# Two layers of attention and expert feed-forward: the shared block's low parts, the small norm operations and some early work placed elsewhere

### What is the reference?

```python
def layer0_ffn(x):                        # 1024 tokens, C = 256, 64 experts of 32 rows, top 6
    y_s, g_s = split(x @ w_shared_up)     # 64 + 64 columns: the shared block
    shared = (silu(g_s) * y_s) @ w_shared_down
    w = top6(sigmoid(x @ w_gate)) / their sum, and at most 128 tokens per expert
    return shared + sum over experts of w_e * (silu(x @ gate_e) * (x @ value_e)) @ w_down_e

x = x + tanh(g_xattn[0]) * causal_convolution(ctx (x) ctx, taps, D) contracted with layernorm(x)
x = x + tanh(g_ffn[0])   * layer0_ffn(layernorm(x))
x = x + tanh(g_xattn[1]) * wkv(k=layernorm(x), v=ctx)
x = x + tanh(g_ffn[1])   * layer1_ffn(layernorm(x))     # 8 experts, top 2, and a shared block
```

### What does the change do?

Group 0 of steps 0 to 3: VectorE writes the 64 low rows below the 64 high rows of the same tile, the shared down weights are stored twice, one set below the other, and two matmuls with 128 rows a sequence take the place of three with 64 (the low by low product is added by this). GpSimd leaves that low part. The epsilon and the sign of the layernorms go from VectorE to GpSimd, except for the first four sequences of q. q's second half is turned at unit 12, not 10. The loads of layer 1's first weights and of two context tiles go from step 0 to step 1, two weight splits go three groups later, the fifth split of layer 0's weights goes behind the first step's exponential, the first two recurrences' `yT` goes ahead of a down product, and one running count goes from step 0 to step 1.

```diff
-Q_TURN = (1, 10)
+Q_TURN = (1, 12)
-SPLIT_AT = {(1, 1): 0, (1, 3): 1, (1, 7): 2, ...
+SPLIT_AT = {(1, 4): 0, (1, 6): 1, (1, 7): 2, ...
     # sync
-                    if n == 0 and g == TURNED_AT:
+                    if n == 1 and g == 1:
                         sp.wait_ge(x1_ok, NPAIR)
-                        for i in range(EARLY1):
-                            part = slice(i * UPG, (i + 1) * UPG)
-                            sp.dma_start(w1_raw[:, part], w1[:, part]).then_inc(w1_in[i], 16)
-                        values(0)
-                        values(1)
+                    if n == 1 and g <= EARLY1:
+                        part = slice((g - 1) * UPG, g * UPG)
+                        sp.dma_start(w1_raw[:, part], w1[:, part]).then_inc(w1_in[g - 1], 16)
+                    if n == 1 and EARLY1 < g <= EARLY1 + 2:
+                        values(g - EARLY1 - 1)
     # GpSimd
             def rstd_q(p):
-                pool.wait_ge(qvar_ok, 2 * (min(p, len(Q_PIECES) - 1) + 1))
+                i = min(p, len(Q_PIECES) - 1)
+                if i < 2:
+                    pool.wait_ge(qvar_ok, 2 * (i + 1))
+                else:
+                    pool.wait_ge(qstep, 2 * B)
+                    pool.tensor_scalar(veq[:, at], mvq[:, at, 1], LN_EPS, None, ALU.add).then_inc(qvar_ok, 1)
+                    pool.tensor_scalar(negmq[:, at], mvq[:, at, 0], -1.0, None, ALU.mult).then_inc(qvar_ok, 1)
+                    pool.wait_ge(qvar_ok, 2 * (p + 1))
             def rstd(n):                       # rstd2 in the same way
+                pool.wait_ge(ln_step, 4 * (n + 1))
+                pool.tensor_scalar(ve[:], mv[:, :, 1], LN_EPS, None, ALU.add).then_inc(var_ok, 1)
+                if n > 0:
+                    pool.wait_ge(xn_ok, TB * n)
+                pool.tensor_scalar(negm[:], mv[:, :, 0], -1.0, None, ALU.mult).then_inc(var_ok, 1)
                 pool.wait_ge(var_ok, 2 * (n + 1))
...
-                if q >= LAG - 1:
+                if q >= LAG - 1 and not merged(*place(q - (LAG - 1))):
                     low(q - (LAG - 1))
-                if m + 1 < NPAIR - 1 and g == at["weights"]:
+                if 0 < m < NPAIR - 2 and g == at["weights"]:
                     counted(m + 1)
+                if m == 1 and g == 3:
+                    counted(1)
     # ScalarE
-            for i in range(5):
+            for i in range(4):
                 high0(i)
...
             exp0(0)
+            high0(4)
     # TensorE, down(q)
-                rows = HS0 if merged(n, g) else P
-                blocks = 1 if merged(n, g) else 2
+                if merged(n, g):
+                    pe.wait_ge(stacked_ok, n + 1)
+                    for i in range(TB):
+                        for w in (w0_hi, w0_lo):
+                            mm = pe.matmul(DN[:, i, 0:C], hT_hi[:, q % 2, 0, i * P:(i + 1) * P], w[:, D0:D0 + C],
+                                           start=(w is w0_hi), stop=False)
+                        mm.then_inc(down_ps, 1)
+                    return
...
+                if q < QN and 0 <= p < 2 and g == QS[m + 1] - QS[m] - 1:
+                    yT(p)                      # ahead of the down products, not behind them
                 if q == TURNED_AT + 1:
                     down(TURNED_AT - LAG)
     # VectorE
             def stats(n):                      # stats2 in the same way, stats_q for its last piece
-                dve.wait_ge(ln_step, 4 * n + 4)
-                dve.tensor_scalar(ve[:], mv[:, :, 1], LN_EPS, None, ALU.add).then_inc(var_ok, 1)
-                dve.tensor_scalar(negm[:], mv[:, :, 0], -1.0, None, ALU.mult).then_inc(var_ok, 1)
+            def low_stacked(q):
+                dve.wait_ge(hT_hi_ok, q + 1)
+                dve.tensor_tensor(hT_hi[HS0:2 * HS0, q % 2, 0], av[0:HS0, q % AVR, 0],
+                                  hT_hi[0:HS0, q % 2, 0].bitcast(F32), ALU.subtract).then_inc(stacked_ok, 1)
...
                 act_of(q)
+                if q >= LAG - 1 and merged(*place(q - (LAG - 1))):
+                    low_stacked(q - (LAG - 1))
     # weights on the host
-        padded_rows(np.asarray(L0_ffn_w_shared_down)),
+        rows_first(np.concatenate([np.asarray(L0_ffn_w_shared_down)] * 2)),
```

More of the change, by code:

```diff
@@ L132, in landed @@
     return sum(PIECES[k] for k in range(i % GR, i + 1, GR))
-SPLIT_AT = {(1, 1): 0, (1, 3): 1, (1, 7): 2, (2, 1): 3, (2, 3): 4, (2, 7): 5,
+SPLIT_AT = {(1, 4): 0, (1, 6): 1, (1, 7): 2, (2, 1): 3, (2, 3): 4, (2, 7): 5,
             (3, 3): 6, (3, 4): 7, (3, 5): 8, (3, 6): 9, (3, 7): 10, (3, 8): 11,
@@ L331, in down_at @@
             if n < NPAIR:
-                return D0 + (0 if g == 0 else (2 * g - 1 + j) * C)
+                return D0 + (2 * g - 1 + j) * C
             return LATE_DOWN + (2 * g + j) * C
@@ L374, in build @@
         rs_ok, rs2_ok, row0_ok = sem("rs_ok"), sem("rs2_ok"), sem("row0_ok")
-        low_last_ok = sem("low_last_ok")
+        low_last_ok, stacked_ok = sem("low_last_ok"), sem("stacked_ok")
         hT_hi_ok, hT_lo_ok, down_ps = sem("hT_hi_ok"), sem("hT_lo_ok"), sem("down_ps")
@@ L551, in rstd2 @@
             def rstd2(p):
+                pool.wait_ge(ln2_step, 4 * (p + 1))
+                pool.tensor_scalar(ve2[:], mv2[:, :, 1], LN_EPS, None, ALU.add).then_inc(var2_ok, 1)
+                if p > 0:
+                    pool.wait_ge(xn2_ok, TB * p)
+                pool.tensor_scalar(negm2[:], mv2[:, :, 0], -1.0, None, ALU.mult).then_inc(var2_ok, 1)
                 pool.wait_ge(var2_ok, 2 * (p + 1))
@@ L572, in low @@
                 pool.wait_ge(hT_hi_ok, q + 1)
[L573 to L578, removed]
+                pool.tensor_tensor(hT_lo[:, q % 2], av[:, q % AVR], hT_hi[:, q % 2].bitcast(F32), ALU.subtract)\
+                   .then_inc(hT_lo_ok, 1)
             def with_values(p):
@@ L1002, in down @@
                         pe.wait_ge(x4_ok, n - NPAIR)
-                rows = HS0 if merged(n, g) else P
-                blocks = 1 if merged(n, g) else 2
+                if merged(n, g):
[6 more added lines that the diff above has]
+                    return
                 for k, h in enumerate((hT_hi, hT_lo)):
                     if k == 1 and q <= QN - LAG:
-                        pe.wait_ge(hT_lo_ok, q + 1)
+                        pe.wait_ge(hT_lo_ok, valued(q))
                     if k == 1 and q > QN - LAG:
                         pe.wait_ge(low_last_ok, q - (QN - LAG))
-                    parts = [(j, w) for j in range(blocks) for w in ((w0_hi, w0_lo), (w0_hi,))[k]]
+                    parts = [(j, w) for j in range(2) for w in ((w0_hi, w0_lo), (w0_hi,))[k]]
                     for i in range(TB):
@@ L1013, in down @@
                             at = down_at(n, g, j)
-                            mm = pe.matmul(DN[:, i, 0:C], h[0:rows, q % 2, j, i * P:(i + 1) * P], w[0:rows, at:at + C],
+                            mm = pe.matmul(DN[:, i, 0:C], h[:, q % 2, j, i * P:(i + 1) * P], w[:, at:at + C],
                                            start=(g == 0 and k == 0 and (j, w) == parts[0]),
@@ L1071, in _ @@
                     yT(Y_BEHIND[m, g])
-                if q < QN and 0 <= p < 2 and g == QS[m + 1] - QS[m] - 1:
-                    yT(p)
         @block.vector
@@ L1098, in stats_q @@
                     dve.bn_aggr(mvq[:, b, :], bstq[:, b, :]).then_inc(qstep, 1)
+                if i == len(Q_PIECES) - 1:
+                    return
                 dve.wait_ge(qstep, 2 * end)
@@ L1167, in stats @@
                 dve.wait_ge(ln_step, 4 * n + 2)
+                if n > 0:
+                    dve.wait_ge(rstd_ok, n)
                 dve.sem_inc(passed_dve, 1)
@@ L1170, in stats @@
                     dve.bn_aggr(mv[:, i, :], bst[:, i, :]).then_inc(ln_step, 1)
-                dve.wait_ge(ln_step, 4 * n + 4)
-                dve.sem_inc(passed_dve, 1)
-                if n > 0:
-                    dve.wait_ge(xn_ok, TB * n)
-                dve.tensor_scalar(ve[:], mv[:, :, 1], LN_EPS, None, ALU.add).then_inc(var_ok, 1)
-                dve.tensor_scalar(negm[:], mv[:, :, 0], -1.0, None, ALU.mult).then_inc(var_ok, 1)
             def add_conv(p):
@@ L1245, in act_of @@
                 if q >= AVR:
-                    dve.wait_ge(hT_lo_ok, q - AVR + 1)
+                    if merged(*place(q - AVR)):
+                        dve.wait_ge(stacked_ok, place(q - AVR)[0] + 1)
+                    else:
+                        dve.wait_ge(hT_lo_ok, valued(q - AVR))
                 if by_vector(n, g):
@@ L1287, in stats2 @@
                 dve.wait_ge(ln2_step, 4 * p + 2)
+                if p > 0:
+                    dve.wait_ge(rstd2_ok, p)
                 dve.sem_inc(passed_dve, 1)
@@ L1290, in stats2 @@
                     dve.bn_aggr(mv2[:, i, :], bst2[:, i, :]).then_inc(ln2_step, 1)
[L1291 to L1296, removed]
             def scan(dst, src):
```

### What does the profiler show before the change?

The page is one execution under the profiler, slowest core; times in us unless marked ns, Lnnn a source line. Parts: engine busy times, 40 slices in busy tenths (PEclk is TensorE's granted clock), DMA queues, the critical chain, the costliest instruction groups (busy, mean ns, idle before and its releaser), DMA issues.

```text
span 336.7 us, 7032 instructions
## 1 busy us (share of the span) xinstructions
PE 328.7 (98%) x2626; PEld 320.4 (95%) x2626; DVE 218.2 (65%) x436; ACT 179.0 (53%) x284; POOL 206.8 (61%) x220
## 2 busy tenths in 40 slices
PE   6999899999999999999999999999999999999996
PEld 5888799999999999999999999999999999999996
DVE  4999999573644576967597673878398743522353
ACT  2359887352474368623866449563965226522232
POOL 4999689265883558737485757988694435333310
PEclk9999999999999999999999999999999999999999
DMA  5999999757542113220356741222120303042100
GB/s 148 331 412 389 234 216 212 153 133 238 154 136 65 33 29 106 61 66 0 98 156 189 228 134 40 62 64 53 28 78 20 96 16 95 31 81 54 41 33 31
DMA packets 27553, 39.95 MB, mean 119 GB/s; under 512 B 4288, under 2 KB 23424, under 8 KB 27520
## 3 DMA queue, kind: packets, MB, share of 16 engines
q1 hardware_dynamic: 26336, 32.93, 31.9%
q0 software_dynamic: 1152, 6.55, 9.6%
q10 hardware_dynamic: 32, 0.02, 0.0%
HBM read 38.12 MB, written 1.37 MB: 117 GB/s over the span
## 4 chain that ended last, share of the span: by engine, by line
PE 83%; DVE 10%; issue 4%; DMA 1%; DVEq 0%; ACT 0%; SPq 0%; ACTq 0%
PE U L981 48%; PE DN L1014 27%; DVE oc L1143 4%; PE M L846 3%; DVE prod L1136 2%; PE M L934 2%; DMA xs<-in_x 1%; DVE bstq L1094 1%; PE DN L889 1%; PE DN L890 1%; PE U L887 1%; PE U L890 1%; PE U L889 1%; PE DN L887 1%; DVE bst L1166 0%
## 5 line engine op out<-in xcount | busy, mean ns | idle before, releaser
L981 PE MATMUL U<-xT_hi,w_hi 128*128 128x256 f32 x488 | 127.2, 283 | 0.0
L981 PE MATMUL U<-xT_hi,w_lo 128*128 128x256 f32 x488 | 125.2, 280 | 0.0
L577 POOL TENSOR_TENSOR hT_lo<-av,hT_hi 128x512 fp32r<-128x512 f32 x55 | 75.7, 1376 | 55.8 <-ACT hT_hi L791 55.7
L981 PE MATMUL U<-xT_lo,w_hi 128*128 128x256 f32 x488 | 96.7, 280 | 0.0
L981 PEld LDWEIGHTS U<-xT_hi,w_hi 128*128 128x128 f32 x488 | 92.0, 189 | 0.6
L981 PEld LDWEIGHTS U<-xT_hi,w_lo 128*128 128x128 f32 x488 | 92.1, 189 | 0.2
L981 PEld LDWEIGHTS U<-xT_lo,w_hi 128*128 128x128 f32 x488 | 74.3, 188 | 0.0
L791 ACT ACTIVATE hT_hi<-av 128x512 fp32r<-128x512 f32 x60 | 37.9, 632 | 60.1 <-PE DN L1014 59.9
L1251 DVE TENSOR_TENSOR sil<-G,U 128x512 f32<-128x512 f32 x44 | 30.1, 684 | 56.0 <-PE U L981 48.9
L1014 PE MATMUL DN<-w_hi,hT_hi 128*128 128x256 f32 (+1 forms) x248 | 63.8, 290 | 0.1
L1014 PE MATMUL DN<-w_lo,hT_hi 128*128 128x256 f32 (+1 forms) x248 | 61.5, 281 | 0.0
(11 more groups left out here) (147 smaller groups left out, 481.0 us busy)
## 6 DMA issues: line engine op xcount, KB each, us to landing
G<-gate_rows SPq DMA_DIRECT2D x136, 64.0 KB, 2.1
w_raw<-in_w SPq DMA_DIRECT2D x8, 800.0 KB, 15.1
w_lo<-in_w POOLq DMA_DIRECT2D x8, 800.0 KB, 9.9
w_raw<-in_w SPq DMA_DIRECT2D x10, 512.0 KB, 4.3
G<-gate_rows SPq DMA_DIRECT2D x16, 128.0 KB, 3.1
tz<-taps_with_d SPq DMA_DIRECT2D x1, 1024.0 KB, 9.8
ct<-in_ctx_t SPq DMA_DIRECT2D x4, 256.0 KB, 4.9
out_x<-xs SPq DMA_DIRECT2D x8, 128.0 KB, 1.8
```

The costliest lines, as they stand in the source:

```text
L577: pool.tensor_tensor(hT_lo[:, q % 2], av[:, q % AVR], hT_hi[:, q % 2].bitcast(F32), ALU.subtract).then_inc(hT_lo_ok, 1)
L981: mm = pe.matmul(dst, w[:, col + t * step:col + t * step + P], xp[:, n % 2, t, :], start=(i == 0), stop=(i == len(parts) - 1))
```

### What were the times without the change?

| | |
|---|---|
| median of three runs | 338.69 us (338.48 to 342.56) |
| the profiled execution's own time | 338.44 us |
| its span in the profile | 336.7 us |
| PE busy | 328.7 us, 98% of the span |
| VectorE, ScalarE, GpSimd busy | 218.2, 179.0, 206.8 us (65, 53, 61%) |
| chain that ended last | PE 83%, VectorE 10%, issue 4%, DMA 1% |
| granted TensorE clock | 1.00 in every stretch |

### What was expected?

TensorE was taken to bound the kernel from about 60 us, with waits mostly through VectorE before that. 338.7 - 0.9 (matmuls) - 1.2 (VectorE) = 336.6 us, expected between 334.8 and 338.4 us.

### Faster or slower?

New time over old: 0.9927, so faster.

The changed kernel takes 336.49 us, median of 13 runs (335.58 to 336.99), beside 338.77 us for the kernel before (13 runs, 338.30 to 342.56). The ratio is 0.9927, with a 95% interval of 0.9912 to 0.9943: a gain of 2.5 us (1.9 to 3.0) by this ratio; the two medians lie 2.3 us apart. The forecast was 336.6 us, 2.1 us less than before.

What follows compares the result with a forecast made beforehand.

Steps and rivals of the forecast that it cites:

- What bounds the kernel: From about 60 us to the end TensorE bounds the kernel, busy 99.89 of 100 us between 200 and 300 us.
- Eight matmuls fewer: Low-part group of the shared block: eight matmuls taken away at 0.118 us spacing, 0.9 us off the end.
- Moving `yT`: Moving the yT transposes, like the layer 1 loads and splits, only reorders work beneath a full TensorE; no gain counted.
- 1.4 us of VectorE spared: Ahead of 60 us waits run mostly through VectorE; sparing it 1.4 us should bring about 1.2 us at the end.
- The sum: Whole kernel: 338.7 us less 0.9 us for matmuls and 1.2 us for VectorE gives 336.6 us.
- The strongest way to the other side: Slower GpSimd in the convolution and ScalarE's first activations held about 3 us: near 340.5 us; no separate chance given.

### Why was the prediction right in its time and wrong in three of its terms?

The time was forecast as 336.6 us, 2.1 us less than before, and is 336.49 us, a gain of 2.5 us. **The main cause is on TensorE, at two places**: the stacked group 0 and the earlier `yT` transposes, put alone on the kernel before, made it 1.9 us faster (0.9943 of its time). The forecast had the total right with one term too small, one missing and one with the wrong sign.

1. *What bounds the kernel.* The step said that from about 60 us on TensorE is full and only its own work counts. Over long stretches this held: with 5.7 us less work on VectorE and 4.7 us more on GpSimd, the stretch from 200 to 300 us still has 849 matmuls, where it had 850. At single places it did not. The kernel before waits 0.54 us for ScalarE at 162 us, and the changed kernel 0.29 us at 79 us and 0.40 us at 260 us for VectorE.

2. *Eight matmuls fewer at 0.118 us each, 0.9 us.* The mechanism held and the size was short. The change also takes the 64-row form out of the step. The timelines show that behind it the next two starts come 0.20 and 0.22 us apart instead of 0.12 and 0.12 us. With the two matmuls that makes 0.42 us in a step, 1.7 us in four. Undoing this part in the changed kernel cost 1.6 us. Put alone on the kernel before it gave 1.0 us (0.5 to 1.6): the 0.4 us of step 0 was lost again at 91 us, where TensorE waited for GpSimd's low part. The later loads, splits and running count, together, take this wait away. The Trainium skill, page TensorEngine Tiling (Array Packing), section Key Properties, says that changing the tiling mode drains TensorE. The 0.18 us at the way out of the 64-row form agrees with that, and no run here shows that a drain is what happens.

3. *Moving `yT` is reordering beneath a full TensorE and worth nothing.* **This step failed.** TensorE was not full at that place: it waited for ScalarE's normalised rows of the recurrence, and ScalarE waited 1.53 us for `yT`. The profile before showed the wait as 0.5 us in the list of waits, which was left out of the sum. From one up product to the transposes behind it the kernel before needs 1.49 us and the changed one 0.68 us, 0.8 us less. With `yT` put back behind the down product the changed kernel took 1.0 us more. Only the first of the two moved `yT` gives this.

4. *1.4 us of VectorE spared ahead of 60 us, 1.2 us of it at the end.* **This step failed too**, and it is the one with the wrong sign. With the norm operations alone moved to GpSimd the kernel before became 1.0 us slower (1.0028, 1.0016 to 1.0040). The spared time itself was counted too low: step 1's epsilon was taken as 0.17 us, from the row of step 0, and its own row has 1.70 us; VectorE's busy time in the first 60 us fell by 2.6 us (51.47 to 48.92 us). The sum looked at VectorE and at GpSimd's busy share and not at who waits for these small operations. ScalarE waits for them: they stand one behind another in GpSimd's order, between two outer products. Each takes 0.22 us and about 0.3 us from start to start, against the 0.2 us forecast. ScalarE's last two normalisations of q therefore start at 23.0 us where all four had started by 22 us, and with q's turn left at unit 10 TensorE waits 0.6 us for them. A second wait comes late: of the ten kernels traced, each of the six that have the steps' norm operations on GpSimd waits 0.4 us near 260 us on TensorE for VectorE's `xs`, and none of the four that have them on VectorE does; 0.3 us is lost there. How much of the 1.0 us the early wait makes is not shown, since traces differ by 0.5 us at that point even where the kernels do not. With q turned later the same move is worth something: taken back in the changed kernel it cost 0.9 us (0.1 to 1.6), and TensorE then waited 0.86 and 0.56 us for VectorE in the convolution. The timeline of GpSimd in the changed kernel, q's second half:

```profile
19.73 0.23 POOL L545 TENSOR_SCALAR veq<-mvq 128x2 f32<-128x2 f32 x1
20.04 0.22 POOL L546 TENSOR_SCALAR negmq<-mvq 128x2 f32<-128x2 f32 x1
20.35 0.71 POOL L548 TENSOR_TENSOR rsq<-veq,nhalf 128x2 f32<-128x2 f32 x1
...
22.81 0.20 POOL L550 TENSOR_TENSOR nbq<-negmq,rsq 128x2 f32<-128x2 f32 x1
```

   The last scale is done at 23.0 us; in the kernel before the same operation starts at 21.19 us and ends at 21.4 us, 1.6 us earlier.

5. *The strongest way to the other side: the fifth weight split, behind the exponential, holds ScalarE's first activations, and the kernel ends near 340.5 us.* They do come later (the first one at 47.58 us, 44.98 us before), but the move is what keeps the kernel from losing. With the fifth split put back ahead of the normalisation and q's turn left at unit 12, TensorE waited 2.8 us and the kernel took 3.1 us more than the changed one. Part of this is the clock: in nine of twelve executions it was below 1.000 (in the trace it was 0.50 from 43 to 45 us, behind the wait), and the other three took 2.0 us more than the changed kernel. The parts belong together: later small operations, a later turn of q, later splits. With all of q's part as before the kernel took the same time as the changed one (0.9923 beside 0.9927). The 340.5 us is not a sum of the terms named: 3 us on 336.6 us are 339.6 us.

6. *The sum.* 0.9 and 1.2 us were forecast. Measured are 1.0 to 1.6 us for group 0, 0.8 to 1.0 us for `yT`, and for all the rest together 0.5 us, which the intervals do not tell from nothing. The time came out because what the sum left out, 0.8 to 1.0 us of `yT` and up to 0.7 us of group 0, is about as large as what it counted for VectorE and the kernel did not get. That is luck.

What one part is worth hangs on the others: undoing group 0, `yT` and the norm operations one at a time cost 1.6, 1.0 and 0.9 us, together 3.5 us of a gain of 2.5 us. What the later loads and the later splits of layer 1's weights do by themselves was not tried.

### What carries over to other kernels?

On an engine that is 98% busy, read each short wait that is left and follow it back one more engine: a wait of 0.5 us here was worth 0.8 us, and it was an order of two instructions. When small operations move to another engine, ask who waits for their result and what stands around them in the new engine's order, before counting what the old engine is spared. The matmuls with 64 rows here were no cheaper than those with 128 (0.12 us apart in both), and a few of them amid full ones made their neighbours dearer; rows that would be idle can hold the low parts. A gain on one engine can be lost again at the next place where another engine was only just in time, as 0.4 us was at 91 us.

### What did the runs show of the hardware that was not expected?

**A tiny VectorE operation lasts until GpSimd's large one beside it ends.** Epsilon, 128 x 2 elements, takes 0.17 us on VectorE at its quickest and up to 1.70 us. In the kernel before, VectorE and then GpSimd:

```profile
54.20 1.70 DVE L1175 TENSOR_SCALAR ve<-mv 128x2 f32<-128x2 f32 x1
```

```profile
53.54 2.32 POOL L393 TENSOR_TENSOR z<-cr 128x512 f32<-128x512 f32 x2
```

The first ends at 55.90 us and the second at 55.86 us. At 163.14 us it is the same: 0.87 us of epsilon end at 164.01 us, GpSimd's low part at 163.99 us. On GpSimd the operation takes 0.217 to 0.230 us in all eight places. The Trainium skill, page SBUF — State Buffer, section Who interferes with whom, says that VectorE's `tensor_scalar` can enter a mode that takes the port pair shared with GpSimd, and that the one that comes second is blocked for the whole instruction. The two pairs of ends agree with it. The GpSimd row holds two operations, and epsilon's 1.70 us is longer than either of them, so here it lasted through the end of one and the whole of the next. This is VectorE time that the change does save. It may have mattered in the kernel before: TensorE waits 0.24 us at 58.00 us for VectorE's `g_tok`, a few operations behind this epsilon, and the changed kernel has no such wait. What that is worth at the end is not shown.

**The way out of a 64-row matmul group** costs 0.18 us, as shown above: starts 0.20 and 0.22 us apart, where two 128-row matmuls stand 0.12 us apart.

**After an idle stretch of 2.8 us the granted TensorE clock was 0.50.** In the changed kernel with the fifth weight split put back ahead of the normalisation, TensorE was busy until 39.8 us and then idle until 42.5 us; from 43 to 45 us its clock was at the lower of its two levels, 1.2 GHz of 2.4, and four matmuls took 1.91 us instead of 1.10 us. Nine of the twelve executions of that kernel show a mean clock below 1.000.
